# Weighted sums of two groups issued back to back in every second group

### What does this kernel compute?

```python
att = jnp.einsum('bhqd,bhkd->bhqk', q, k) * scale   # 16 heads, T = 1024
att = att + alibi[None]
att = att + causal[None, None]
att = jax.nn.softmax(att.astype(jnp.float32), axis=-1)
y = jnp.einsum('bhqk,bhkd->bhqd', att, v)           # the weighted sums
...
x = _layernorm(x + y @ Wo)
x = _layernorm(x + shared_expert(x) + routed_experts(x))
```

### Which lines change?

The weighted sums of two groups are issued one directly behind the other in every second step, and the steps between have none. With 9 groups in a unit the pairs lie differently in even and odd units: in an odd unit the first step has the sum of the unit before's last group and the sum of its own first. ScalarE's copy of PSUM bank 3 for an even unit moves into the next unit's step 1, and its copy of bank 2 in odd units from step 4 to step 5. The maximum tiles are dealt as 4 and 5 to a step as before. In the last unit the same pairing is applied, and the last two groups' sums come together at its end.

```diff
--- before.py
+++ after.py
@@ -97,11 +97,11 @@
 GROUPS = 9
 SB = 3
 LEAD, AHEAD = 3, 15
-LONG, SHORT = "SMSMSMWMSM", "SMSMSMWMS"
-ORDER = (SHORT, LONG) * 4 + (SHORT,)
+PAIR, PLAIN = "SMSMSMWWMSM", "SMSMSMSM"
+ORDERS = ((PLAIN, PAIR) * 4 + (PLAIN,), (PAIR, PLAIN) * 4 + ("SMSMSMWWMS",))
 ROUTE_OPS = 7
-LAST_ORDER = ("SSSWS", "SSSWS", "SRSSWRS", "SPSPSPWPS", "SPSPSPWPS", "SSSWS", "STSSWS", "SLSSWS", "W")
-assert NA % 2 == 0 and GROUPS % STEP == 0 and sum(o.count("M") for o in ORDER) == NA
+LAST_ORDER = ("SSSWWS", "SSSS", "SRSSWWRS", "SPSPSPPS", "SPSPSPWWPS", "SSSS", "STSSWWS", "SLSSS", "WW")
+assert NA % 2 == 0 and GROUPS % STEP == 0 and all(sum(o.count("M") for o in order) == NA for order in ORDERS)
 
 
 def max_index(u, t, last=False):
@@ -586,12 +586,13 @@
                 if u + 2 < NU:
                     todo += max_stream(u + 2)[:AHEAD]
                 for s in range(1, GROUPS + 1):
-                    at = 0
-                    for c in ORDER[s - 1]:
+                    at, owed = 0, u * GROUPS + s - 2
+                    for c in ORDERS[u % 2][s - 1]:
                         if c == "M":
                             some(todo, 1)
                         elif c == "W":
-                            weigh(u, s - 1)
+                            weigh(owed // GROUPS, owed % GROUPS)
+                            owed += 1
                         elif s < GROUPS or u + 1 < NU:
                             score(u + s // GROUPS, s % GROUPS, at)
                             at += 1
@@ -868,20 +870,26 @@
                     act.wait_ge(s_tp, KC * c + kc + 1)
                     act.activation(x1T_part(c)[:, kc, :], ps[:, turn_bank[c][kc], :], ACT.Copy).then_inc(s_x1T, 1)
 
+            def late_copy(u):
+                act.wait_ge(s_pv, u * GROUPS + GROUPS + 3)
+                act.wait_ge(s_yst[1], u * 16 + 16)
+                act.activation(yU[:, 1, :], ps[:, 3, :], ACT.Copy).then_inc(s_yev, 1)
+
             def step(u, last=False):
                 for s in range(1, GROUPS):
                     weights(u, s)
+                    if s == 1 and u % 2:
+                        late_copy(u - 1)
                     if last and s == GROUPS - 2:
                         copy_turned(0)
-                    if s == 4:
+                    if s == 4 + u % 2:
                         act.wait_ge(s_pv, u * GROUPS + 4 + 3)
                         act.wait_ge(s_yst[0], u * 16 + 16)
                         act.activation(yU[:, 0, :], ps[:, 2, :], ACT.Copy).then_inc(s_yev, 1)
                 if not last:
                     weights(u + 1, 0)
-                act.wait_ge(s_pv, u * GROUPS + GROUPS + 3)
-                act.wait_ge(s_yst[1], u * 16 + 16)
-                act.activation(yU[:, 1, :], ps[:, 3, :], ACT.Copy).then_inc(s_yev, 1)
+                if u % 2:
+                    late_copy(u)
 
             weights(0, 0)
             for u in range(NU):
```

### What did one profiled run look like?

The page is one execution under the profiler, slowest core; times in us unless marked ns, Lnnn a source line. Parts: engine busy times, 40 slices in busy tenths (PEclk is TensorE's granted clock), DMA queues, the critical chain, the costliest instruction groups (busy, mean ns, idle before and its releaser), DMA issues.

```text
span 548.4 us, 7482 instructions
## 1 busy us (share of the span) xinstructions
PE 513.4 (94%) x2538; PEld 254.3 (46%) x2538; DVE 300.9 (55%) x633; ACT 235.0 (43%) x470; POOL 177.6 (32%) x247
## 2 busy tenths in 40 slices
PE   5897999999999999997989999999999999999991
PEld 2343333333333433331543576465656566566661
DVE  1699888979798888890531572421213233233341
ACT  2532476767677676777554204101112222222220
POOL 4422131413122212141220510771023545545543
PEclk9998899999999999999987998899999999999997
DMA  7672453727282717174001530251131222222220
GB/s 227 117 207 82 78 173 68 184 66 203 57 213 52 215 50 206 44 227 115 24 1 54 163 126 1 74 198 36 57 96 41 76 69 66 70 68 67 59 48 29
DMA packets 36868, 54.92 MB, mean 100 GB/s; under 512 B 5647, under 2 KB 24931, under 8 KB 36724
## 3 DMA queue, kind: packets, MB, share of 16 engines
q1 hardware_dynamic: 29792, 30.96, 21.9%
q0 software_dynamic: 7040, 23.50, 14.1%
HBM read 34.76 MB, written 17.52 MB: 95 GB/s over the span
## 4 chain that ended last, share of the span: by engine, by line
PE 79%; DVE 12%; DMA 3%; ACT 2%; issue 1%; POOL 1%; SPq 1%; POOLq 0%; DVEq 0%; ACTq 0%
PE ps L784 14%; PE ps L568 11%; PE ps L700 11%; PE ps L543 10%; PE ps L557 8%; DVE mx L950 8%; PE ps L803 7%; PE ps L713 4%; PE ps L513 3%; PE ps L795 2%; PE ps L545 2%; PE ps L658 2%; PE ps L638 2%; DMA cb<-in_cb 1%; PE ps L723 1%
## 5 line engine op out<-in xcount | busy, mean ns | idle before, releaser
L950 DVE TENSOR_REDUCE mx<-ps 128x1 f32<-128x512 f32 (+4 forms) x312 | 183.0, 644 | 29.0 <-PE ps L545 20.7
L863 ACT ACTIVATE probs<-ps 128x512 f32<-128x512 f32 x288 | 152.1, 604 | 82.2 <-PE ps L557 82.2
L543 PE MATMUL ps<-qk_or_dn 127*128 127x512 bf16 (+3 forms) x384 | 118.5, 334 | 5.1 <-DVE mx L950 3.7
L557 PE MATMUL ps<-qk_or_dn 127*128 127x512 bf16 x288 | 101.4, 383 | 2.5 <-ACT probs L863 1.3
L1248 POOL TENSOR_SCALAR_AFFINE_SELECT probs<-probs 128x512 f32<-128x512 f32 x64 | 40.5, 633 | 172.7 <-ACT probs L863 172.6
L784 PE MATMUL ps<-wgu,tmp 128*128 x184 | 82.9, 593 | 0.1
L568 PE MATMUL ps<-probs,Vs 128*32 128x512 f32 x576 | 78.4, 617 | 0.7 <-ACT probs L863 0.7
L543 PEld LDWEIGHTS ps<-qk_or_dn 127*128 127x128 bf16 x384 | 37.4, 98 | 80.4 <-DVE mx L950 63.8
L1161 DVE TENSOR_TENSOR tmp<-tmp,ps 128x512 f32<-128x512 f32 x23 | 15.8, 688 | 64.9 <-PE ps L784 64.9
L545 PE MATMUL ps<-cb 128*128 128x128 bf16 x256 | 51.3, 225 | 0.0
L784 PEld LDWEIGHTS ps<-wgu,tmp 128*128 128x128 f32 x184 | 33.2, 190 | 33.4 <-issue 33.3
(11 more groups left out here) (129 smaller groups left out, 508.9 us busy)
## 6 DMA issues: line engine op xcount, KB each, us to landing
wgu<-in_gu POOLq DMA_DIRECT2D x8, 1024.0 KB, 6.2
qk_or_dn<-qparts SPq DMA_DIRECT2D x36, 128.0 KB
yT<-yU SPq DMA_DIRECT2D x16, 256.0 KB, 2.1
qk_or_dn<-in_dn SPq DMA_DIRECT2D x8, 512.0 KB, 5.9
tmp<-xs SPq DMA_DIRECT2D x23, 128.5 KB, 2.3
qparts<-wgu SPq DMA_DIRECT2D x6, 384.0 KB, 3.6
tmp<-yT SPq DMA_DIRECT2D x34, 64.0 KB
xs<-rows POOLq DMA_DIRECT2D x1, 2056.0 KB, 12.7
```

The lines of the kernel that those rows point to most:

```text
L543: mm = pe.matmul(o, q, K6[k][0:KROWS, k0:k0 + w], start=True, stop=not masked)
L557: pe.matmul(o, K6[k][0:KROWS, kb * P:(kb + 1) * P], Q6[k][0:KROWS, :, qi * P:(qi + 1) * P], start=True, stop=True).then_inc(s_st, 1)
L863: act.activation(probs[:, 4 * (s % 3) + p, :], ps[:, 4 + (4 * s + p) % SB, :], ACT.Exp, scale=SCALE).then_inc(s_exp, 1)
L950: dve.tensor_reduce(o, ps[:, a_bank(u, t), 0:nh * w].rearrange("p (h w) -> p h w", h=nh), AX.X, ALU.max).then_inc(s_amax, 1)
```

### How fast was the old version?

| | before |
|---|---|
| median of 3 runs | 549.06 us |
| the profiled execution | 550.14 us, span 548.4 us |
| TensorE busy | 513.4 us (94%), 2538 matmuls |
| VectorE busy | 300.9 us (55%) |
| ScalarE busy | 235.0 us (43%) |
| chain that ended last | PE 79%, DVE 12%, DMA 3% |

### What happened to the run time?

The edit cost 3.3% of the run time.

| | before | after |
|---|---|---|
| median | 548.47 us (10 runs) | 565.43 us (10 runs) |
| the profiled execution | 550.14 us, span 548.4 us | 562.18 us, span 560.4 us |
| ratio after / before | | 1.033, 95% interval 1.0292 to 1.0369 |
| TensorE busy | 513.4 us | 510.8 us |

The kernel is 3.3% slower, 17 to 18 us. TensorE is busy for 2.6 us less, and it is idle for 49.6 us of the span where it was idle for 35.0.

The account below looks back on a forecast made before the run. TensorE was taken to bound the first seven units, busy 41.88 of 42 us; 549.1 us less 6 gained, plus 3 given back, gave 546.0 us, between 541.0 and 550.5.

Parts of the forecast that it names:

- The copies moved by a step stay ahead of the next use of their banks: ScalarE's moved copies of PSUM banks: claimed to finish before the banks are used again; no time was counted for them.
- In the last unit I count nothing: Last unit, where exponentials and projections were said to bound: no gain or loss counted.
- The saving of a pair, 0.10 to 0.25 us: TensorE's paired weighted sums: entering and draining paid once per pair, over some 32 pairs 3 to 8 us gained.
- entering: Start of a weighted sum on TensorE: it starts 0.31 us behind the matmul ahead instead of 0.21, 0.10 us extra.
- filling and draining: The four narrow products of a weighted sum on TensorE: estimated to cost 0.05 to 0.15 us per sum.
- I take off about half of the gain: Between pairs, TensorE waits 0.1 to 0.3 us on a bank where maxima are 512 wide: 3 us given back.
- ScalarE has room: ScalarE in the first seven units: busy 29.77 of 42 us, so claimed to have room; no time counted.
- The way named to the slower side: VectorE's gap exceeds its 5.5 us slack: 32 pairs lose 0.2 us each, 555 us; only over 2% slower given odds, 0.04.

### Why was the prediction wrong?

I forecast 546.0 us (541.0 to 550.5), a small gain, from a kernel at 549.06; it takes 565.43 us, 3.3% more than before. Main cause: for even units the change moves ScalarE's copy of PSUM bank 3 into the next unit, and the sync engine's queue, worked in order, has the store of that copy ahead of the load of a coming unit's q and k and ahead of the reciprocals of batch 0's softmax denominators. Three loads and one transfer of the reciprocals came late, TensorE stood 8.5 us and 2.6 us for them, and its clock fell behind two of the waits. With all pairs and the late copy kept, and only that queue reordered (the load issued ahead of the store, and earlier), the kernel took 550.45 us, ratio 1.0071: about 14 of the 18 us are that order. The same shows without any pair: single sums with the late copy took 555.67 us, ratio 1.0149, and with the queue reordered as well 547.96 us, ratio 1.0034.

Step by step:

- **"The copies moved by a step stay ahead of the next use of their banks": the step that failed.** It is true, and it was the wrong question. I followed the copy to the next matmul that writes the bank, not to the store that waits for it and to what stands behind the store. The profile before showed it: in the sync engine's timeline the store at 90.44 us is followed at 90.82 us by the load that TensorE needs at about 106.7 us. That slack of 16 us shrank to 12 in the changed kernel, where the store was 1.75 us later and TensorE came to the need about 2 us earlier.
- **Nothing said of the DMA load.** The late load also runs alongside GpSimd's bulk loads: from 98 to 106 us the sync engine's queue moved 0.35 MB while those took up 83% of the DMA engines' time. With the bulk loads issued two steps later it moved 1.01 MB in the same 8 us, and TensorE did not wait for it, with a slack of 11.9 us. The Trainium skill (DMA: Bandwidth & Descriptors, Issuing engines are not separate DMA queues) says that transfers started by different engines run on the same 16 DMA engines and interleave. The trace agrees: the two queues' shares add up to all of the 16 engines' time in those 8 us (82.9% and 19.2%).
- **"In the last unit I count nothing": wrong, by about 6 to 9 us.** The reciprocals stood behind the same late store, and they had no slack before the change: they were read back at 259.86 us and TensorE's matmul on them started at 261.58. With that store alone left in its late place the kernel took 558.51 us, ratio 1.0239, about 9 us more than with the queue wholly reordered. The wait was 2.57 us, but TensorE then worked at half clock (0.50 granted, 1.2 GHz) for the 10 us from 270 to 280, with 29 matmuls where the reordered queue had 53. In the changed kernel the same wait is 2.58 us, the half clock behind it ended before 280 us, and the last unit lost 5.6 us against the reordered queue. The Trainium skill (TensorE: Matmul & The Clock Gate, HAM oscillation — how this bites in real kernels) describes a kernel in which waits of about 3 to 5 us for DMA between bursts of matmuls leave the next burst at the slow clock. The trace agrees for the wait of 3.85 us (0.57 granted in the 4 us from 108 us). The clock also fell behind the shorter waits of 2.57 and 2.58 us, and it stayed at 1.00 behind those of 2.24 and 2.43 us.
- **The saving of a pair, 0.10 to 0.25 us: right.** It is 0.24 us, 7.7 us over 32 pairs. (By the terms given, 0.10 us for entering and 0.05 to 0.15 for filling and draining, the range begins at 0.15.)
- **"I take off about half of the gain": right in kind, too small.** VectorE runs dry in a pair, 1.3 to 1.7 us, and TensorE then waits on its three banks. With pairs inside units alone, 28 of them, the ratio is 0.9995 (0.9946 to 1.0044), and a unit takes 28.11 us against 27.93: all of the gain is given back, not half.
- **"ScalarE has room": wrong.** It has room on average (29.77 of 42 us busy), but it too runs dry in a pair and is then behind, most of all where it copies a bank between two exponentials. With pairs inside units alone TensorE loses about 0.8 us per unit to waits on ScalarE, where it lost less than 0.1, and about 0.7 us to VectorE, where it lost 0.4.
- **The way named to the slower side, VectorE's gap with 0.2 us lost per pair, 555 us: not what happened.** Pairs inside units alone lose nothing clear.

With the queue reordered 0.7% stay lost. Two units take 56.96 us there (the transposes of the maxima start at 107.57, 164.53 and 221.49 us), against 2 x 28.11 with pairs inside units alone and 2 x 27.93 before. Over six units that is 171.17 us against 167.53 before, 3.6 us, which is about the 0.7%. TensorE has a wait of 0.95 us on VectorE ahead of that transpose in every second unit. None of the kernel before, the one with pairs inside units alone and the one with the late copy and the reordered queue has it, so it comes with what only the full change has: the pairs across the border of two units, or the copy of bank 2 a step later in odd units. Which of them it is was not tried, nor was the pairing of the last unit by itself.

### What carries over to other kernels?

When a change delays a copy that a store waits for, follow the issuing engine's queue: everything that stands behind the store is delayed with it, and the slack to look up is that of the transfer behind, from its issue to the engine that needs it. Late transfers can land later than their delay, because they meet others. A wait of 2 or 3 us can cost more than its length when TensorE's clock falls behind it; here one of 2.57 us came to about 9. Grouping short blocks of one engine saves their entries only if the engines that it feeds have work queued for the length of the group. Here three tiles of 0.64 us under a group of 1.9 us were not enough for VectorE, and ScalarE, which looked free on average, fell behind as well.

### What did the runs show of the hardware?

Waits of nearly one length had opposite effects on TensorE's clock. In the changed kernel it stayed at 1.00 behind 2.24 and 2.43 us in the middle units, and behind 2.58 us in the last unit the granted clock was 0.50 in the 4 us that followed. With the late copy alone it fell behind a wait of only 2.33 us in the last unit (0.56 and 0.58 in the 8 us from 267 us). TensorE was busy in all of the 5 us ahead of the waits of 2.24 and 2.43 us, and in 4.33 and 4.02 of 5 us in the stretches from 260 to 270 us ahead of the wait of 2.58 us. That alone does not settle it: ahead of the wait of 3.85 us it was busy all the time too, and the clock fell, and with the queue reordered it was busy 4.33 and 4.05 of 5 us in the last unit (255 to 265 us), without such a wait, and the clock stayed at 1.00. What decides between these cases is not shown. Two windows of the changed kernel around the wait of 2.24 us, and two around that of 2.58 us (the figure before the DMA share is the granted clock):

```profile
165.00:169.00 4.00, 1.76 (x18) 1.12 (x17) 2.83 (x9) 1.98 (x5) 0.62 (x1) 1.00 0.83 266
169.00:173.00 4.00, 4.00 (x32) 1.52 (x30) 2.24 (x7) 2.23 (x5) 0.63 (x1) 1.00 0.07 21
...
268.00:272.00 4.00, 1.17 (x3) 0.29 (x3) 0.00 (x0) 2.99 (x7) 1.27 (x2) 0.99 0.26 89
272.00:276.00 4.00, 3.45 (x8) 0.82 (x12) 1.22 (x1) 0.81 (x2) 0.00 (x0) 0.50 0.03 9
```

The kernel before loses clock of its own in its profiled execution of 550.14 us: 0.74 from 280 to 290 us, 0.75 from 290 to 300 and 0.84 from 340 to 360. With pairs inside units alone the clock was 1.00 in all three stretches, in an execution of 543.72 us. The two groups of times of the kernel before lie about 5 us apart and differ in their mean granted clock, so that much of a total can be the clock and not the change.

A transfer of 8 KB is not safe from bulk loads by being small. The rows of the maxima took 1.9 us to landing (median) in the changed kernel; with the bulk loads two steps later they took 4.3 us and held TensorE for up to 3.19 us.
